# Second graph layer: two-block and one-block bit steps, and the order of near and far products

### What is the reference?

```python
e = si[:, :, None] + sj.T[None, :, :]
e = jnp.where(e > 0, e, ALPHA * e)
mask = adj[:, None, :] > 0
e = jnp.where(mask, e, NEG_INF)
attn = jax.nn.softmax(e, axis=-1)
out = jnp.einsum('nhm,mhd->nhd', attn, h).reshape(N, H * D)
```

### What does the change do?

A pair becomes one ring entry of 8 KB, and the ring has four such entries. One AND of 8 KB makes both near units; one XOR of 8 KB, in place, makes both far units after the pair's near products are done. An entry is rewritten once its far products are done. TensorE multiplies near(jj) and then far(jj-1). The VectorE order is AND(jj), XOR(jj-1); the last XOR of a half comes after the first AND of the next half, and the sums after that. Only the very first pair keeps its AND in two parts. To make room, the fourth ring entry lies in the arena of the scaled h, and the scratch buffers of the scaled h (`prods`) lie over tensors of the first layer; gamma and beta are loaded later. `TAKEN_PAIRS` is empty, so its branches make nothing.

```diff
-        near_u32 = [part(arena_a, 16384 + n * 4096, [HALF // 2], u32) for n in range(RING)]
-        far_u32 = [part(arena_a, 32768 + k * 4096, [HALF // 2], u32) for k in range(2)]
+        TAKEN_PAIRS = ()
+        pair_bytes = [arena_a[:, 16384 + n * 8192:24576 + n * 8192] for n in range(RING - 1)] + [ring_b]
+        pair_u32 = [v.bitcast(u32).rearrange("p (k w) -> p k w", k=2) for v in pair_bytes]
 ...
             def compare_unit(h, g, jj, k):
-                if u >= RING:
-                    act.wait_ge(q_used, u - RING + 3)
-                    act.wait_ge(rest_made, u - RING + 3)
+                pair = (2 * h + g) * PAIRS + jj
+                if pair >= RING:
+                    act.wait_ge(far_used, pair - RING + 1)
 ...
-            def keep_near(h, g, jj, k):
-                nc.vector.tensor_tensor(near_u32[u % RING], near_u32[u % RING], adjacency(g, jj, k),
-                                        ALU.bitwise_and).then_inc(q_made, 1)
-            def keep_far(h, g, jj, k):
-                dve.wait_ge(q_made, u + 3)
-                dve.wait_ge(rest_used, u + 1)
-                nc.vector.tensor_tensor(far_u32[k], near_u32[u % RING], adjacency(g, jj, k), ALU.bitwise_xor)\
-                    .then_inc(rest_made, 1)
+            def keep_near(h, g, jj, ks=slice(0, 2)):
+                dve.wait_ge(cmp_act, 2 * pair + ks.stop)
+                both = pair_u32[pair % RING][:, ks]
+                nc.vector.tensor_tensor(both, both, adjacency(g, jj, ks), ALU.bitwise_and)\
+                    .then_inc(near_made, ks.stop - ks.start)
+            def keep_far(h, g, jj):
+                dve.wait_ge(near_used, pair + 1)
+                both = pair_u32[pair % RING][:, ks]
+                nc.vector.tensor_tensor(both, both, adjacency(g, jj, ks), ALU.bitwise_xor).then_inc(far_made, 1)
 ...
             def pair(h, g, jj):
-                keep_near(h, g, jj, 0)
-                keep_near(h, g, jj, 1)
-                if before and jj == 0:
+                keep_near(h, g, jj)
+                if jj > 0:
+                    keep_far(h, g, jj - 1)
+                else:
+                    keep_far(*before, PAIRS - 1)
                     sums(*before)
-                keep_far(h, g, jj, 0)
-                keep_far(h, g, jj, 1)
 ...
+            keep_far(H, 1, PAIRS - 1)
             sums(H, 1)
 ...
+            def near_products(h, g, jj):
+                wait_value(pe, near_made, pair * 2 + 2)
 ...
+                last.then_inc(near_used, 1)
+            def far_products(h, g, jj):
+                wait_value(pe, far_made, pair + 1)
 ...
+                    last.then_inc(far_used, 1)
             with pe.Fori(0, HEADS) as h:
                 for g in range(2):
-                    for jj in range(NU // 2):
+                    for jj in range(PAIRS):
+                        near_products(h, g, jj)
+                        if jj > 0:
+                            far_products(h, g, jj - 1)
+                    far_products(h, g, PAIRS - 1)
```

More of the change, by code:

```diff
@@ L99, in gnn_two_layers @@
         RING = 4
-        near_i8 = [part(arena_a, 16384 + n * 4096, [HALF, 2], i8) for n in range(RING)]
-        near_u32 = [part(arena_a, 16384 + n * 4096, [HALF // 2], u32) for n in range(RING)]
-        near_f8 = [part(arena_a, 16384 + n * 4096, [HALF, 2], f8) for n in range(RING)]
-        far_u32 = [part(arena_a, 32768 + k * 4096, [HALF // 2], u32) for k in range(2)]
-        far_f8 = [part(arena_a, 32768 + k * 4096, [HALF, 2], f8) for k in range(2)]
-        PRODS = 4
-        arena_b = sb("arena_b", [P, NB * W0 * 2], u8)
+        V0_BYTES = NB * W0 * 2
+        PRODS = 4
+        PAIRS = NT // 2
+        TAKEN_PAIRS = ()
+        CH = 4
+        NCH = NB // CH
+        GROUPS = 2 * NB + 2 * len(TAKEN_PAIRS)
+        group_at = [c * 2 * CH + 2 * len([jj for jj in TAKEN_PAIRS if jj < c]) for c in range(NCH)]
+        arena_b = sb("arena_b", [P, V0_BYTES + GB * DH * 4], u8)
         v0 = part(arena_b, 0, [NB, W0], bf16)
@@ L116, in gnn_two_layers @@
         by_a1 = part(arena_b, 22528, [2, HEADS, DH], f32)
[L117 to L124, removed]
+        v1 = part(arena_b, 0, [GROUPS, 3, C1], bf16)
+        v1_bytes = GROUPS * W1 * 2
+        ring_b = arena_b[:, v1_bytes:v1_bytes + 8192]
+        res = part(arena_b, v1_bytes + 8192, [GB, 2, C1], f32)
+        xb = part(arena_b, V0_BYTES, [2, 2, D], f32)
+        pair_bytes = [arena_a[:, 16384 + n * 8192:24576 + n * 8192] for n in range(RING - 1)] + [ring_b]
+        pair_i8 = [v.bitcast(i8).rearrange("p (k i b) -> p k i b", k=2, b=2) for v in pair_bytes]
+        pair_u32 = [v.bitcast(u32).rearrange("p (k w) -> p k w", k=2) for v in pair_bytes]
+        pair_f8 = [v.bitcast(f8).rearrange("p (k i b) -> p k i b", k=2, b=2) for v in pair_bytes]
         arena_d = sb("arena_d", [P, 2 * E0 * 4], u8)
@@ L133, in gnn_two_layers @@
         ones = sb("ones", [P, P], f32)
-        wx1 = sb("wx1", [P, E1], f32)
-        hsum0 = sb("hsum0", [P, D], f32)
+        wx1_hsum0 = sb("wx1_hsum0", [P, E1 + D], f32)
+        wx1, hsum0 = wx1_hsum0[:, 0:E1], wx1_hsum0[:, E1:E1 + D]
         hsum1 = sb("hsum1", [P, HEADS, C1], f32)
[L137 to L141, removed]
+        gam_bet = sb("gam_bet", [P, 2 * CH * C1], f32)
+        gam, bet = gam_bet[:, 0:D], gam_bet[:, D:2 * D]
+        agg_prod = sb("agg_prod", [P, 2 * CH * C1], f32)
+        agg = agg_prod[:, 0:2 * C0].rearrange("p (k c) -> p k c", k=2)
+        cent_hT = sb("cent_hT", [P, 4, D], f32)
+        cent, hT = cent_hT[:, 0:2, :], cent_hT[:, 2:4, :]
+        prods = [v.rearrange("p (j b c) -> p j b c", b=2, c=C1)
+                 for v in (gam_bet[:, :], agg_prod[:, :], wx1_hsum0[:, 0:2 * CH * C1],
+                           cent_hT[:, :, :].rearrange("p k d -> p (k d)")[:, 0:2 * CH * C1])]
         stats = sb("stats", [P, 2, 6], f32)
@@ L248, in gnn_two_layers @@
         cmp_dve = sem("cmp_dve")
[L249 to L252, removed]
+        nsj_made = sem("nsj_made")
+        hsum1_done = sem("hsum1_done")
+        near_made = sem("near_made")
+        far_made = sem("far_made")
+        near_used = sem("near_used")
+        far_used = sem("far_used")
+        v1_taken = sem("v1_taken")
         bank_done = sem("bank_done")
@@ L348, in v1_product @@
                 dve.wait_ge(v1_made, m - PRODS + 1)
+            elif m == PRODS - 1:
+                dve.wait_ge(exps_made, 4)
             bd_h = bd[:, h, js, :]
@@ L364, in v1_low @@
             nc.vector.tensor_tensor(dst[:, :, 2, :], prod, dst[:, :, 1, :], ALU.subtract).then_inc(v1_made, 1)
+            if c in TAKEN_PAIRS:
+                dve.wait_ge(v1_made, h * NCH + c + 1)
+                at = group_at[c]
+                nc.vector.tensor_scalar(v1[:, at + 2 * CH:at + 2 * CH + 2], v1[:, at + 5:at + 9:2],
+                                        -1.0, None, ALU.mult).then_inc(v1_taken, 1)
         def v1_high(act, h, c):
@@ L451, in _ @@
                     rows(h, g)
+            sp.wait_ge(v1_made, HEADS * NCH)
+            for to, vector in ((gam, gamma), (bet, beta)):
+                sp.dma_start(to, vector.partition_broadcast(P)).then_inc(gb_in, 16)
             for u in range(2):
@@ L656, in compare_unit @@
                     last = nc.scalar.activation(
-                        near_i8[u % RING][:, :, p], srow[g], ACT.Sign, scale=-1.0,
+                        pair_i8[pair % RING][:, k, :, p], srow[g], ACT.Sign, scale=-1.0,
                         bias=nsj[:, h, jj * 4 + 2 * k + p:jj * 4 + 2 * k + p + 1])
@@ L666, in _ @@
             act.wait_ge(bexp_in, 1)
-            act.wait_ge(rest_used, 2)
+            act.wait_ge(hsum1_done, 2)
             for k, slope in enumerate((1.0, SLOPE)):
@@ L929, in _ @@
             flatten_si(1)
-            nc.vector.tensor_scalar(nsj[:, :, :], sj, -1.0, None, ALU.mult).then_inc(q_made, 2)
-            nc.vector.memset(small[:, 15:16], 0.0).then_inc(rest_made, 2)
-            dve.wait_ge(q_made, 2)
+            nc.vector.tensor_scalar(nsj[:, :, :], sj, -1.0, None, ALU.mult).then_inc(nsj_made, 1)
+            dve.wait_ge(nsj_made, 1)
             dve.wait_ge(tr_pe, 1)
@@ L956, in _, with adjacency @@
             nc.vector.tensor_tensor(t_b, t_b, row_max, ALU.subtract).then_inc(aexp_in, 1)
-            dve.wait_ge(rest_used, 2)
+            dve.wait_ge(hsum1_done, 2)
             nc.vector.tensor_copy(hsum1[:, :, 0:DH], ps[:, 5 * BANK:5 * BANK + D]
                                   .rearrange("p (h d) -> p h d", d=DH)).then_inc(bank_read, BANKS)
-            def adjacency(g, jj, k):
-                return adj_u32[:, jj * 2 + k, g * (HALF // 2):(g + 1) * (HALF // 2)]
+            def adjacency(g, jj, ks):
+                return adj_u32[:, jj * 2:jj * 2 + 2, g * (HALF // 2):(g + 1) * (HALF // 2)][:, ks]
@@ L966, in compare_last @@
             def compare_last(h, g, jj):
[L967 to L971, removed]
+                pair = (2 * h + g) * PAIRS + jj
+                if pair >= RING:
```

(119 more changed lines are left out.)

13 lines of the change are left out of this document (3 added, 10 removed).

### What did one profiled run look like?

The page is one execution under the profiler, slowest core; times in us unless marked ns, Lnnn a source line. Parts: engine busy times, 40 slices in busy tenths (PEclk is TensorE's granted clock), DMA queues, the critical chain, the costliest instruction groups (busy, mean ns, idle before and its releaser), DMA issues.

```text
span 775.8 us, 23504 instructions
## 1 busy us (share of the span) xinstructions
PE 629.9 (81%) x9936; PEld 538.6 (69%) x9936; DVE 624.7 (81%) x1092; ACT 589.7 (76%) x518; POOL 69.4 (9%) x103
## 2 busy tenths in 40 slices
PE   0827999999999945879996898978889978989860
PEld 0813666666666625878986898978889968988860
DVE  4855465656464456789999999999989999999998
ACT  0778454545454347999998999998999998999841
POOL 0580000000000000000000000000000000030055
PEclk9956999999999967999999999999999999999885
DMA  6723979898988021001010010010010010010022
GB/s 226 302 101 112 391 286 363 319 365 314 368 315 335 16 70 56 2 3 57 3 55 5 3 57 3 3 57 3 3 56 3 3 57 3 3 57 3 2 69 95
DMA packets 20968, 88.08 MB, mean 114 GB/s; under 512 B 2305, under 2 KB 11393, under 8 KB 11393
## 3 DMA queue, kind: packets, MB, share of 16 engines
q1 hardware_dynamic: 19712, 86.06, 29.0%
q10 hardware_dynamic: 1152, 0.49, 0.3%
HBM read 82.28 MB, written 4.26 MB: 112 GB/s over the span
## 4 chain that ended last, share of the span: by engine, by line
PE 40%; DVE 32%; issue 14%; ACT 12%; DMA 2%; POOL 1%; SPq 0%; DVEq 0%; ACTq 0%; POOLq 0%
PE ps L1249 21%; PE ps L1311 11%; DVE arena_a L988 10%; ACT arena_a L656 9%; DVE arena_a L980 4%; PE ps L1214 4%; DVE arena_b L1000 3%; DVE arena_a L971 3%; PE ps L1194 2%; ACT arena_b L604 2%; DMA arena_b<-in_x_dram 2%; DVE arena_b L364 1%; DVE hx L795 1%; POOL bd L493 1%; DVE hT L1114 1%
## 5 line engine op out<-in xcount | busy, mean ns | idle before, releaser
L1311 PE MATMUL ps<-arena_b,arena_a 128*128 128x99 bf16 x8192 | 392.0, 210 | 71.2 <-DVE arena_a L980 37.4
L1311 PEld LDWEIGHTS ps<-arena_b,arena_a 128*128 128x128 fp8e4 x8192 | 381.1, 99 | 82.1 <-issue 80.1
L656 ACT ACTIVATE arena_a<-arena_a,nsj 128x2048 int8<-128x2048 f32 x216 | 413.9, 1993 | 17.2 <-PE ps L1311 14.5
L1249 PE MATMUL ps<-arena_b,adjT 128*128 128x388 bf16 x1024 | 180.5, 333 | 13.3 <-ACT arena_b L604 13.3
L980 DVE TENSOR_TENSOR arena_a<-arena_a,adjT 128x1024 uint32<-128x1024 uint32 x128 | 153.6, 1219 | 18.8 <-ACT arena_a L656 18.7
L1249 PEld LDWEIGHTS ps<-arena_b,adjT 128*128 128x128 fp8e4 x1024 | 99.6, 98 | 84.8 <-ACT arena_b L604 10.5
L988 DVE TENSOR_TENSOR arena_a<-arena_a,adjT 128x1024 uint32<-128x1024 uint32 x128 | 154.6, 1215 | 2.8 <-PE ps L1311 2.8
L557 ACT ACTIVATE adjT<-ps 128x1024 uint16<-128x1024 uint16 x64 | 62.2, 1021 | 95.8 <-PE ps L1214 95.8
L752 DVE TENSOR_SCALAR arena_a<-arena_a 128x2048 fp8e4<-128x2048 int32 x48 | 58.5, 1223 | 11.8 <-DMA arena_a<-in_adj_dram 11.6
L872 DVE RECIPROCAL rstd<-std 128x2 f32<-128x2 f32 x16 | 2.6, 165 | 70.5 <-ACT std L610 70.5
L493 POOL TENSOR_TENSOR bd<-bd,hx 128x128 f32<-128x128 f32 x64 | 31.4, 490 | 239.6 <-ACT hx L627 207.7
(11 more groups left out here) (138 smaller groups left out, 355.6 us busy)
## 6 DMA issues: line engine op xcount, KB each, us to landing
arena_a<-in_adj_dram SPq DMA_DIRECT2D x64, 1024.0 KB, 7.0
arena_a<-si_rows SPq DMA_DIRECT2D x8, 1024.0 KB, 4.7
arena_b<-in_x_dram SPq DMA_DIRECT2D x4, 512.0 KB, 8.4
arena_c<-in_x_dram SPq DMA_DIRECT2D x16, 128.0 KB, 5.2
x_rows<-arena_c SPq DMA_DIRECT2D x16, 128.0 KB, 1.9
arena_a<-x_rows SPq DMA_DIRECT2D x2, 1024.0 KB, 4.9
out_dram<-arena_a SPq DMA_DIRECT2D x8, 256.0 KB, 2.1
arena_b<-in_L_gnn_w_att_dram ACTq DMA_DIRECT2D x1, 128.0 KB, 6.4
```

What stands on the lines that cost most here:

```text
L656: last = nc.scalar.activation(near_i8[u % RING][:, :, p], srow[g], ACT.Sign, scale=-1.0, bias=nsj[:, h, jj * 4 + 2 * k + p:jj * 4 + 2 * k ...
L1249: last = nc.tensor.matmul(ps_l0[s % 2][B % 2], adj_f8[:, J // 2, B * P:(B + 1) * P, J % 2], v0[:, J, :], start=(J == 0), stop=(J == NB - 1))
L1311: ins = nc.tensor.matmul(ps_acc[:, bank, at:at + W1], (far_f8[k] if b else near_f8[(2 * jj + k) % RING])[:, n * P:(n + 1) * P, p], v1[:, 2 ...
```

### How fast was the old version?

| | |
|---|---|
| median of three runs | 780.98 us (780.82 to 782.09) |
| profiled execution, its own time | 777.93 us |
| its span, first to last instruction | 775.8 us |
| mean granted TensorE clock, share of full speed | 0.934 |
| PE busy | 629.9 us (81%) |
| DVE busy | 624.7 us (81%) |
| ACT busy | 589.7 us (76%) |
| POOL busy | 69.4 us (9%) |

### What was predicted before the run?

In the second layer VectorE and ScalarE share the limit, then ScalarE alone. Merges -9, less idle time -2 and the longer end +3 sum to -8 us: 773 us, range 765 to 784.

### What happened to the run time?

Run time went up by 0.97%.

The changed kernel takes 787.21 us (median of six runs, 785.78 to 788.57), the kernel before 780.72 us in the same comparison. The ratio of the means is 1.0097, with a 95% interval of 1.0064 to 1.013: slower by about 1%, which is 7.6 us by the means and 6.5 us by the medians. The profiled execution has a span of 785.7 us (775.8 before) and a granted TensorE clock of 0.920 (0.934).

A forecast was written before the change was run, and what follows sets the result against it.

The forecast's parts named there:

- VectorE then needs about 6.63 us a pair: Second layer: VectorE's need per pair after the merges, from 6.77 us of work before, beside ScalarE's 6.68.
- VectorE and ScalarE share the limit, and ScalarE becomes it: Second layer: both engines limit before (6.77 and 6.68 us a pair); after the change ScalarE does at 6.68.
- A merge saves about 0.07 us, 9 us in all: VectorE's ANDs and XORs, second layer: one large operation replaces two, saving about 0.07 us at each of 127 merges.
- 2.27 and 2.21 us: VectorE, second layer: two single operations take 2.27 us from start to start; the large one should take 2.21.
- The deeper ring takes 2 us of idle time away: Second layer: of ScalarE's 13.6 and VectorE's 7.0 us of waits, mostly around ends of halves, 2 us go.
- The stronger way to a slower end: Half ends: last XOR waits behind next AND; TensorE stands 3 us at seven ends, about 796 us; slower had 0.23.
- The end of the last half: After the last AND, TensorE still has near 7, far 6 and far 7 to do: 3 us more.

### Why was the prediction wrong?

The forecast was 773 us with a range of 765 to 784; 787.2 was measured, and slower instead of faster. The main cause is that the new order makes VectorE, which sets the pace, wait in two places for which the forecast's sum has nothing. One is the ends of the halves: moving nothing but the last XOR of each half ahead of the next half's first AND brought the changed kernel from 787.2 us (1.0097 of the kernel before) to 781.0 (1.0034). The other is the large AND, which waits for VectorE's own comparison of signs: splitting the ANDs again on top of that move brought it to 776.1 us (0.9969), below the kernel before. Each is worth about 5 us; the gain that the merges should have brought was lost in them.

The step of the prediction that failed is "VectorE then needs about 6.63 us a pair": it takes the merged operations off VectorE's work and lets all of this come off the time, with no new wait in the pairs or at the inner ends.

**VectorE and ScalarE share the limit, and ScalarE becomes it: VectorE stayed the limit.** With the last XORs moved and the ANDs split, splitting each XOR of 8 KB into two of 4 KB as well cost 4.5 us for 64 more operations, 0.07 us apiece. So VectorE's time counts in full when its order is right. No run shows ScalarE setting the pace.

**A merge saves about 0.07 us, 9 us in all: right for the operation, wrong for the place.** The forecast's own figures, 2.27 and 2.21 us, differ by 0.06, which is 8 us at 127 merges; the trace has 0.07. Large operations follow each other at 2.20 us where two small ones took 2.27. The Trainium skill's page "Vector Engine (DVE) Microarchitecture Reference", section "Measured stream behaviour on trn2", has about 75 ns per instruction besides 1.04 ns per element. The trace agrees, since small ones follow at 1.135 us and 1024 elements at 1.04 ns are 1.07, which leaves 0.07. But the forecast took it that the large AND could start as the small one had. The AND of a pair starts 1.42 us after the comparison and not 1.19, because it reads the comparison's output, which the first small AND didn't. VectorE makes a comparison in 40 of the 64 pairs: 40 x 0.23 = 9 us, as much as all merges save. With the last XORs moved, splitting the ANDs again made the kernel faster by 4.9 us; that fits the 9 us of waits less 4 us for 63 more operations. In the kernel before, moving the comparison directly ahead of the small AND that reads it cost 6.5 us without adding an operation. With every merge undone in the order of the change, the time stayed at 786.8 us.

The page "Perfetto Trace Analysis" of the Trainium skill, section "DVE / Act Engine Instruction", ends an instruction's record with the acknowledged write and has the semaphore propagate after that. The trace agrees as far as it goes: the AND starts 0.14 us after the comparison's recorded end (738.89 + 1.28 to 740.31), where one that doesn't wait starts 0.09 us ahead of it.

**The deeper ring takes 2 us of idle time away: it took more, and the order gave more back.** Between 350 and 720 us, VectorE's ANDs waited 1.9 us for ScalarE in place of 7.0, and ScalarE waited 6.8 us ahead of its comparisons in place of 13.6. But from the first half's sums to the last half's, VectorE's idle time went from 8.6 to 19.3 us. By their places in the timeline, 4.7 us stand ahead of ANDs that follow a comparison (none before), 5.7 ahead of the sums (1.0 before) and 7.2 ahead of XORs (0.6 before). ScalarE's idle time over the same stretch rose too, from 16.0 to 27.8 us.

**The stronger way to a slower end was named, with a wrong size.** The prediction named the rival that the last XOR of a half waits behind the next half's first AND, so that TensorE stands still for 3 us at each of seven ends, 21 us; it left this out of its sum. The mechanism is what happened. TensorE stood still for 2.3 to 2.5 us ahead of the last far products at three of the six ends between the first half's sums and the last's, and for 0.74 us at the other three, and moving the XOR was worth 5 to 6 us in all. The forecast weighed TensorE's standstill; what the time shows is that VectorE waits with it: for the far products ahead of the sums (0.77 to 1.08 us at six ends) and for late near products ahead of the next XOR (1.15 to 2.41 us at three). The move took 6.8 us of these 10.1 us away.

**The end of the last half: 3 us expected, 2.6 by the trace.** From the last AND to the sums it is 10.4 us in place of 5.6, but 2.2 us of this are an XOR that used to come ahead of that AND. The rest is 1.8 us more waiting for TensorE and a last XOR that takes 0.8 us longer. None of the runs mended it. With nothing merged and the last XORs of the inner halves moved the kernel was still 0.33% slower than before (1.0033), about 2.6 us. The trace of that run has two candidates, and no run separates them: its last end, and ANDs and XORs that took longer while GpSimd was at work (4.51 us for two ANDs and 3.62 us for two XORs, where two take 2.35).

In steps, by the ratios: the lag and the deeper ring alone, with the last XORs at their own half's end, are 0.33% slower than the kernel before; the large XOR takes 0.64% off, the large AND adds 0.65%, and the last XOR behind the next AND adds 0.63%. That is 2.6 - 5.0 + 5.1 + 4.9 us. The intervals of these ratios reach 0.2 to 0.3% to either side; the runs themselves don't overlap from one step to the next (779.1 to 781.7, 774.1 to 777.3, 778.4 to 781.7 and 785.8 to 788.6 us).

**TensorE's clock** was granted at full speed for less of the stretch, 0.95 against 0.97 in the mean. With the last XORs moved it was 0.96 with large operations (slower than the kernel before), 0.96 with the ANDs split (faster) and 0.95 with everything split (slower), so it doesn't follow the time across these. Within the kernel before it does: of its 38 executions beside these runs, the 13 with a mean clock of 0.941 or more took 774.5 to 776.5 us and the 10 with 0.928 or less 781.6 to 783.3. All six executions of the changed kernel had 0.917 to 0.920 and took 785.8 to 788.6, longer than the kernel before at 0.923 (781.7 to 783.3). So a part of the 7.6 us may go with the clock, but not all of it; no run separates what the clock adds. It shows in products that begin after a standstill of TensorE: behind the 2.53 us at the fourth half's end 64 of them took 4.51 us at a granted clock of 0.63, against 3.01 us for 64 at 520.03 at full speed (1.00). With the last XOR moved, the last far products of that half follow without a standstill and take 3.01 us. This can be part of the waits of the sums and XORs.

### What carries over to other kernels?

Before two operations are merged, look at what each of them waits for: the merged one waits for both, and if one input is the result of the instruction just ahead on the same engine, the wait can cost more than the merge saves; here the independent first half of the work had hidden it. (Of the forms that were run, an AND in two parts and an XOR in one was the fastest.) When one product is made to lag behind another, look at the ends of the loops, where the lag has to be caught up, and keep the lagging step ahead of the next loop's first step. On an engine that sets the pace, count the idle time that a new order gives it besides the work that it takes away.

### What did the runs show of the hardware that had not been expected?

Two VectorE instructions of which the second doesn't wait for the first overlap by 0.08 to 0.09 us in the record; one that waits for its predecessor's result starts 0.10 to 0.14 us after the predecessor's recorded end. The difference, 0.2 us, is three times what a whole instruction costs besides its elements (0.07 us).

Some of VectorE's bit operations took longer where GpSimd was at work at the same time. In the kernel with nothing merged and the last XORs moved, two ANDs of 4 KB took 4.51 us, where two take 2.35 elsewhere:

```profile
688.99 7.22 POOL L546 TENSOR_TENSOR arena_a<-arena_a,gam_bet 128x512 f32<-128x512 f32 x4 [405.57 <-DMA arena_a<-x_rows]
689.33 4.51 DVE L995 TENSOR_TENSOR arena_a<-arena_a,adjT 128x1024 uint32<-128x1024 uint32 x2
```

In the changed kernel GpSimd began such work at 751.48, and the last XOR (752.98) took 3.13 us in place of 2.29. In these two traces, that of the kernel before and those with the last XORs moved and either nothing or the ANDs split, no bit operation from 350 us on is longer by 0.1 us or more except beside such work. But not each one beside it is: the changed kernel's XOR at 697.62 took its 2.29 us with GpSimd busy from 697.98. No run took GpSimd's work away, so its part in this is not shown.

At the turn of TensorE's loop over heads its first product came some 3 us after the last one had ended (2.58 to 3.31 us in the changed kernel, attributed to no other engine). In the kernel before the gap is 3.53 to 3.75 us there, and the profile attributes it to the sums. None of the runs looked into its cause.
